# A low-rank, gathered FFN and mixer kernel: fewer heads of G before the steps, chunks moved to the end of a step, long matmuls in a row, stored masks

## Chip, cores and metric

One core of one Trainium2 chip runs the whole program. The metric is the device time of one execution in microseconds (us); lower is better.

## What is computed

x has 32 sequences of 128 rows and 2048 columns. Two residual steps follow each other:

```python
# step 1: low-rank adapter of each sequence, then one small FFN per head on permuted columns
t = (x @ B[a].T) @ A[a].T                 # rank 16, adapter a of the sequence
t = gelu(t[:, perm] per head @ up) @ down # 16 heads, 128 -> 512 -> 128
x = x + t[:, unperm]
# step 2: a mixer over the 128 rows (channels) of a sequence, then a dense layer
h = gelu(W_sess[s].T @ (x * cmask) + b_sess[s])      # 128 -> 256
y = (h.T @ W2 + b2) * tmask                          # 256 -> 128, tmask: column < length of the sequence
x = x + y @ dequant(qweight) * scale + bias
```

A[a] and `up` are folded: for each head, G = A_rows(head) x up(head) is made once for all 8 adapters, and the hidden product of a head is then (B x) times G. All products keep nearly f32 accuracy: operands are split into a high and a low part (two f32r parts, or three bf16 parts of G and of Bx), and partial products are added.

## The kernel before, in words

There are three stages.

**Stage 0 (the head)** makes two things. `weights(n)` (L740) makes G for heads 2n and 2n+1: `up_sb` is loaded by `load_up` (L421, 512 KB), the rows of A by 16 gathers on POOL (L570), TensorE multiplies (L747), ScalarE writes the bf16 high part (L965), VectorE the middle and low parts (L1237 to L1241), and three DMAs of 256 KB store them to `g_dram` (L968). There are 8 such pairs. `bx_chunk(g, c)` (L751) makes a quarter of Bx for group g of four sequences: 32 matmuls (L762) on 1 MB of xT that SyncE loads in two halves of 512 KB (`load_chunk`, L411). A half is loaded again only after its last use. Four chunks make a group; VectorE adds them up from PSUM (`bx_add`), splits the sum in three bf16 parts (`bx_parts`), and these are stored to DRAM and loaded back in another layout as `bxw` (`load_bx`, L441). `AHEAD = 2` groups are done in stage 0. `stage0_order` (L98) fixes the order on TensorE, ScalarE and VectorE. VectorE also makes small tables there (`tables`, L1182), and splits the session weights (`wsp`), which ScalarE stores to DRAM (L992). `enter_stage1` is a barrier of TensorE, ScalarE, VectorE and POOL.

**Stage 1** has 128 steps (4 quarters x 8 groups x 4 heads; a step is one head and one group) and 8 steps of drain. `step(i, k, group)` is written out for each engine, for eight steps at a time (`step_loop`, L83). It is a software pipeline. Step s holds, with the step whose item each part treats in brackets: hidden products in two halves of 8 short matmuls [s] (L793), the gelus of both halves, each computed twice (L999, L1001) and the low part (L1291) [s], the down product in two halves of 6 long matmuls [s-1] (L814), the sum x1 = xt + DN (L1349) [s-1], the turn of x1 (4 transposes, L880) [s-2], its split (L1057, L1337), the mixer product (6 long matmuls, L847) and its gelu [s-6], the product with W2 (6 long matmuls, L861) [s-7], b2 added by ScalarE (L1045), the mask by VectorE (L1306) and the turn of y (4 transposes, L828) [s-8], its copy and store. TensorE's order in a full step is: hidden 0, turn of x, down half 0, hidden 1, (a chunk), down half 1, turn of y, `load_adapters` in every fourth step (four register loads, L784), mixer product, W2 product. In the first 24 steps a chunk of a later group is made in each step; it shares PSUM bank TY with the turn of y. A step has 24 long matmuls (512 columns), 16 of 128 columns and 8 transposes.

POOL gathers the rows of x and of the session weights, scatters x1, and in quarter 0 picks columns of B for the next group (`pick_b`) and splits and stores Bx of later groups (`later_bx`, L621: 4 operations, 12 DMAs); at the end of each quarter it splits the next down weights (`down_parts`, L612). All of that stands in one order by hand (`iteration`, L650, one per group of four steps). SyncE's order is `iteration(j, par)` at L463: the chunks, then `load_bx`.

**Stage 2** is the dense layer: 3584 long matmuls (L932, L934).

Of the kernel before, what the change touches and what calls it, by code (L numbers as in the profile page):

```python
# [26 lines left out]
F32 = mybir.dt.float32  # L27
# [9 lines left out]
P = 128  # L37
# [5 lines left out]
GB = 4  # L43
# [10 lines left out]
AHEAD = 2  # L54
KC = NK // HQ
CREDIT = 1
BXS = 16 * 3 * GB
# [24 lines left out]

def step_loop(engine, body, tail):  # L83


    for k in range(UNROLL):
        body(0, k, k // HQ + AHEAD)
    with engine.Fori(1, (NG - AHEAD) // 2) as i:
        for k in range(UNROLL):
            body(i, k, 2 * i + (k // HQ + AHEAD))  # L90
    with engine.Fori((NG - AHEAD) // 2, LAST) as i:
        for k in range(UNROLL):
            body(i, k, None)
    for k in range(tail):
        body(LAST, k, None)


def stage0_order(chunk, select, weights):  # L98


    pairs = {2: (0, 1), 3: (2,), 4: (3, 4), 5: (5, 6), 6: (7,)}
    for n in range(AHEAD * HQ):
        chunk(n // HQ, n % HQ)
        for pair in pairs.get(n, ()):
            weights(pair)
        if select and n % HQ == HQ - 1:
            select(n // HQ)
# [8 lines left out]
def build(nc, xT, adown, bdown, up, down, w_sess, b_sess, w2, b2, qw, dense, perm, perm_row,  # L116
          adapter, session, chan_len, time_len, ident, expand, rows, out):
    with ExitStack() as top:
# [8 lines left out]
        bx_dram = nc.dram_tensor("bx_parts", [NG, P, GT], BF16).ap()  # L127
        ws_dram = nc.dram_tensor("ws_parts", [NS * C + 1, 2 * HID], F32).ap()
        y_dram = nc.dram_tensor("y_rows", [NIT, P, HQ, GT], F32).ap()
        x1_dram = nc.dram_tensor("x1_rows", [NG * D, GT], F32).ap()  # L130
        tot_dram = nc.dram_tensor("y_tot", [B * P], F32).ap()
# [18 lines left out]
        w_idx = sb(st01, "w_idx", [P, NIT, GB], I32)  # L150
        ad_v = sb(st01, "ad_v", [P, NIT + 1, GB], I32)
        time_f = sb(st01, "time_f", [P, B], F32)
        permrow_f = sb(st01, "permrow_f", [P, D], F16)
# [17 lines left out]
        s_apg = sem("a_rows_loaded")  # L171
# [23 lines left out]
        st0 = ExitStack()  # L195
        up_sb = sb(st0, "up_sb", [P, 2, 2, M], F32)
        arow = sb(st0, "arow", [P, NK, P], F32)
        acol = sb(st0, "acol", [P, 2, 2, P], F32)
        zrow = sb(st0, "zrow", [1, 2 * HID], F32)
        gpart = sb(st0, "gpart", [P, 2, 3, 2, M], BF16)  # L200
        grest = sb(st0, "grest", [P, 2, M], F32)
        cmask = sb(st0, "cmask", [P, B], F32)
        w_row = sb(st0, "w_row", [P, 2, B], F32)
        wraw = sb(st0, "wraw", [P, NS, HID], F32)
        wsp = sb(st0, "wsp", [P, NS, 2, HID], F32R)
        draw0 = sb(st0, "draw0", [P, HQ, MT * P], F32)
# [4 lines left out]
        tl_i = sb(st0, "tl_i", [P, B], I32)  # L211
        pr_i = sb(st0, "pr_i", [P, D], I32)
        bs_sb = sb(st0, "bs_sb", [P, 2, NS], F32)
        seq = sb(st0, "seq", [P, NS, B], F32)
        pmod = sb(st0, "pmod", [P, NK], I32)
        st0.close()
# [11 lines left out]
        yb = sb(st1, "y_biased", [P, 512], F32)  # L228
# [11 lines left out]
        bx_sb = sb(stb, "bx_sb", [P, C], F32)  # L240
# [3 lines left out]
        draw = sb(stc, "draw", [P, HQ, MT * P], F32)  # L244
        stc.close()
# [33 lines left out]
        s_yb = sem("y_bias_added")  # L279
# [18 lines left out]
        raw_a = sb(st2, "y_raw_a", [P, 6, GT], F32)  # L298
        sb(st2, "over_qraw", [P, 3, HD], I32)
        raw_b = sb(st2, "y_raw_b", [P, 2, GT], F32)  # L300
# [3 lines left out]
        y_raw = [raw_a[:, n, :] for n in range(6)] + [raw_b[:, n, :] for n in range(2)]  # L304
# [25 lines left out]

        block = top.enter_context(nc.Block())
        SMALL = 16 * 10
# [50 lines left out]
        def store_first_bx(eng, g):  # L383

            for b in range(GB):
                cols, rows_b = slice(b * C, (b + 1) * C), slice(32 * b, 32 * b + R)
                for copy in range(2):
                    eng.dma_start(bx_dram[g, 0:96, cols].rearrange("(x c r) t -> c r x t", x=3, c=2)[copy],
                                  bxp[rows_b, :, :]).then_inc(s_bst, 16)
                eng.dma_start(bx_dram[g, 96:128, cols].rearrange("(c r) t -> r c t", c=2),  # L390
                              bxp[rows_b, 0, :].rearrange("p (o t) -> p o t", o=1).broadcast_to([R, 2, C])).then_inc(s_bst, 16)
# [15 lines left out]
        def _(sp):  # L407
# [22 lines left out]

            for n in range(AHEAD * HQ):
                load_chunk(n // HQ, n % HQ)
                if n == 1:
                    load_down(0, draw0)
                    load_up(0)
                    load_up(1)
                elif 2 <= n:
                    load_up(n)


            def load_bx(g, par, free, stored):  # L441
                g = g if isinstance(g, int) else sp.snap(g)
                if not (isinstance(stored, int) and stored == 0):
                    wait(sp, s_bst1, stored)
                    sp.sem_inc(s_sp_seen, 1)
                wait(sp, s_u, free)
                sp.dma_start(bxw[:, par, :],
                             bx_dram[bass.ds(g, 1), :, :].rearrange("o p m -> (o p) m")).then_inc(s_bld1[par], 16)

            for q in range(NQ):  # L450
                for hq in range(HQ):
                    h = q * HQ + hq

                    wait(sp, s_u, 2 * (STEPS // NQ * q - HQ + 1 + hq) if q else 0)
                    if h % 2 == 0:
                        sp.wait_ge(s_gst[h // 2 % 2], 48 * (h // 4 + 1))
                    for rep in range(4):

                        parts, lo, n = ((0, 2), 2 * R * rep, 2 * R) if rep < 3 else ((2, 3), 6 * R, R)
# [1076 lines left out]
```

## Time and profile before

| | us |
|---|---|
| median of 3 runs (lowest, highest) | 2029.91 (2028.55, 2030.13) |
| the profiled execution, device time | 2028.25 |
| its span in the trace | 2026.3 |

| stretch of the trace | from, to | length |
|---|---|---|
| stage 0, up to the first hidden product | 0 to 117.6 | 117.6 |
| steps 0 to 7 | 117.6 to 174.6 | 57.0 |
| steps 8 to 25 (chunks in all but the last two) | 174.6 to 374.9 | 200.3 |
| steps 26 to 127 | 374.9 to 1138.1 | 763.2 |
| drain, and the way into stage 2 | 1138.1 to 1181.4 | 43.3 |
| stage 2 | 1181.4 to 2026.3 | 844.9 |

"T" below is the time at which the first hidden matmul of a step starts. An entry of the timeline is a start, a duration and a number of instructions that were merged; matmuls overlap, so the distance from one start to the next is what a matmul costs, and not its duration. All steps of one kind look alike to some hundredths of a us.

### The profile page before, as it was taken

To read this page: it belongs to the slowest core of one execution; us is meant where nothing else is said; L and a number is where in the kernel's file an instruction comes from. 1 tells how busy PE (TensorE), PEld (TensorE's weight loads), DVE (VectorE), ACT (ScalarE), POOL (GpSimd) and SP (SyncE) were. 2 spreads that over 40 slices of the span, in tenths; PEclk is the share of its full clock that TensorE was granted. 3 is DMA by queue.
4 is the path that set the end of the run, shared out by engine and by line. 5 is a ranking of instruction groups with operands and counts; after the bars stand their busy time and mean duration, and the time that the engine had idled before them with its cause. 6 is when DMAs were issued, how large, how long until landed. Compare 5 with 4: busy or idle time off the path is not lost. (4 is left out here: it accounts for less than half of the span.)

```text
span 2026.3 us, 37800 instructions
## 1 busy us (share of the span) xinstructions
PE 1857.7 (92%) x10784; PEld 1481.1 (73%) x10785; DVE 1440.1 (71%) x2064; ACT 1357.8 (67%) x1835; POOL 761.9 (38%) x813
## 2 busy tenths in 40 slices
PE   2458878999999999999999979999999999999996
PEld 1146656778888788877888758777888788878885
DVE  3445555788888888888888767988377836783677
ACT  1145556888888888888888745656565656566654
POOL 4227654575555656465546257201010100010001
PEclk9779999999999999999999989999999999999998
DMA  7976665674457545485445388768466845774675
GB/s 242 329 221 208 206 209 180 170 197 140 138 171 203 151 151 155 151 216 160 131 140 181 97 290 293 224 206 294 125 191 223 274 131 185 235 257 147 188 234 193
DMA packets 228985, 397.12 MB, mean 196 GB/s; under 512 B 26497, under 2 KB 104705, under 8 KB 226306
## 3 DMA queue, kind: packets, MB, share of 16 engines
q1 hardware_dynamic: 102000, 198.38, 32.1%
q0 software_dynamic: 48384, 152.87, 22.9%
q10 hardware_dynamic: 78482, 44.48, 7.6%
q8 instruction: 50, 0.82, 0.2%
q14 instruction: 69, 0.57, 0.1%
HBM read 285.52 MB, written 110.12 MB: 195 GB/s over the span
## 5 line engine op out<-in xcount | busy, mean ns | idle before, releaser
L932 PE MATMUL psum<-yh,qf 128*128 128x512 f32 x1792 | 701.0, 391 | 20.7 <-DVE yl L1409 12.4
L934 PE MATMUL psum<-yl,qf 128*128 128x512 f32 x1792 | 698.6, 390 | 0.0
L932 PEld LDWEIGHTS psum<-yh,qf 128*128 128x128 f32 x1792 | 337.2, 188 | 98.9 <-issue 13.8
L934 PEld LDWEIGHTS psum<-yl,qf 128*128 128x128 f32 x1792 | 337.2, 188 | 68.7
L814 PE MATMUL psum<-act_h,dwt 128*128 128x512 f32 x1024 | 345.3, 418 | 3.1 <-DVE act_l L1291 3.1
L1291 DVE TENSOR_TENSOR act_l<-act_raw,act_h 128x1024 fp32r<-128x1024 f32 x256 | 317.8, 1241 | 25.3 <-ACT act_raw L1001 25.3
L720 POOL DMA_DIRECT2D out<-out_rows x128 | 69.2, 540 | 667.1 <-DVE out_rows L1454 656.6
L1104 ACT ACTIVATE qf<-qi 128x1024 fp32r<-128x1024 int8 x160 | 171.5, 1072 | 179.5 <-PE psum L934 144.9
L999 ACT ACTIVATE act_h<-psum 128x1024 fp32r<-128x1024 f32 x256 | 265.0, 1035 | 17.6 <-PE psum L793 17.4
L1001 ACT ACTIVATE act_raw<-psum 128x1024 f32<-128x1024 f32 x256 | 266.8, 1042 | 0.0
L1306 DVE SCALAR_TENSOR_TENSOR y_masked<-permrow_f,time_f,y_biased 128x512 f32<-128x512 f32 (+1 forms) x128 | 98.7, 771 | 211.0 <-ACT y_biased L1045 211.0
L1030 ACT ACTIVATE act_raw<-psum,bias_v 128x512 f32<-128x512 f32 x256 | 162.1, 685 | 117.3 <-PE psum L847 113.4
L601 POOL DMA_INDIRECT x_rows<-xt,step_x_idx x128 | 144.9, 1132 | 243.7 <-DVE xt L1349 222.3
L814 PE MATMUL psum<-act_l,dwt 128*128 128x512 f32 x512 | 202.6, 396 | 0.0
L814 PEld LDWEIGHTS psum<-act_h,dwt 128*128 128x128 f32 x1024 | 174.0, 190 | 32.3 <-issue 4.9
L1409 DVE TENSOR_TENSOR yl<-y_sum,yh 128x512 fp32r<-128x512 f32 x160 | 122.5, 766 | 88.8 <-ACT yh L1121 88.5
L793 PEld LDWEIGHTS psum<-bxw,gw 112*128 x2048 | 117.0, 98 | 92.2 <-issue 91.3
L793 PE MATMUL psum<-bxw,gw 112*128 112x128 bf16 x2048 | 161.4, 221 | 22.2 <-DMA bxw<-bx_parts 19.5
L847 PE MATMUL psum<-x1c_h,ws 128*128 128x512 f32 x512 | 173.4, 420 | 7.5 <-issue 7.5
L584 POOL DMA_INDIRECT xt<-xT,step_x_idx x128 | 156.9, 1226 | 58.3 <-issue 31.9
L593 POOL DMA_INDIRECT ws<-ws_parts,step_w_idx x128 | 155.5, 1215 | 60.7 <-issue 37.6
L1317 DVE TENSOR_TENSOR mixer_l<-act_raw,mixer_h 128x1024 fp32r<-128x1024 f32 x128 | 159.3, 1245 | 4.4
(108 smaller groups left out, 2869.8 us busy)
## 6 DMA issues: line engine op xcount, KB each, us to landing
y_raw_a<-y_rows SPq DMA_DIRECT2D x288, 256.0 KB, 4.4
xch<-xT SPq DMA_DIRECT2D x64, 512.0 KB, 4.9
x1r<-x_rows SPq DMA_DIRECT2D x128, 256.0 KB, 4.8
out<-out_rows POOLq DMA_DIRECT2D x128, 256.0 KB, 4.4
y_rows<-y_turned ACTq DMA_DIRECT2D x120, 256.0 KB, 2.6
y_raw_b<-y_rows SPq DMA_DIRECT2D x96, 256.0 KB, 4.7
gw<-g_parts SPq DMA_DIRECT2D x48, 256.0 KB, 4.6
g_parts<-gpart ACTq DMA_DIRECT2D x24, 256.0 KB, 4.7
```

The lines of the kernel that those rows point to most:

```text
L584: nc.gpsimd.indirect_dma_start(xt[:, par, hq, :], None, xT[:], bass.IndirectOffsetOnAxis(ap=sx_idx[:, par, hq:hq + 1], axis=0)).then_inc(s ...
L793: mm = nc.tensor.matmul(u[:, m, b * C:(b + 1) * C], g_tile, bxw[0:KG, k // HQ, b * C:(b + 1) * C], start=True, stop=True)
L814: mm = nc.tensor.matmul(DN, dwt[:, hq, w, m, :], a[:, dn[1] % 2, m // 2, m % 2, :], start=(m == 0 and n == 0), stop=(m == MT - 1 and n == 2))
L847: mm = nc.tensor.matmul(u[:, x, :], ws[:, par, b, w, x * P:(x + 1) * P], a[:, par, b, :], start=(n == 0), stop=(n == 2))
L932: nc.tensor.matmul(psum[:, n, :], qf[:, x % QF, n * P:(n + 1) * P], yh[:, x % 4, :], start=first_mm, stop=False, skip_group_check=True)
L934: mm = nc.tensor.matmul(psum[:, n, :], qf[:, x % QF, n * P:(n + 1) * P], yl[:, x % 4, :], start=False, stop=kk == HK - 1, skip_group_check ...
L999: nc.scalar.activation(ah[:, k % 2, part, :, :], U[(k + part) % 2], ACT.Gelu)
L1001: nc.scalar.activation(raw[:, part, :, :], U[(k + part) % 2], ACT.Gelu).then_inc(s_gl, 1)
L1030: a = nc.scalar.activation(raw[:, 2, x, :], U[k % 2][:, x, :], ACT.Gelu, bias=bias_v[:, x, bass.ds(b, 1)])
L1104: nc.scalar.activation(qf[:, x % QF, :], qi[:, p, kk, :], ACT.Copy).then_inc(s_qf, 1)
L1291: v.tensor_tensor(al[:, par, slot, :, :], raw[:, slot, :, :], ah[:, par, slot, :, :].bitcast(F32), ALU.subtract).then_inc(done_sem, 1)
L1317: v.tensor_tensor(ml[:], raw[:, 2, :, :], mh[:].bitcast(F32), ALU.subtract).then_inc(s_gs1, 1)
```

## The change

- `EARLY = 8`: only the G of heads 0 to 7 (4 pairs) is made in stage 0. The other 8 heads are made in quarter 1, one in every fourth step, by one matmul of 512 columns (f32) into DN at the end of the step; VectorE copies it to SBUF, POOL splits it (`late_g`: two casts, two subtractions of 128x512), stores it with one DMA, and gathers the next rows of A.
- `AHEAD = 1`: one group of Bx in stage 0. The chunks of groups 1 to 7 are made in steps 0 to 25, at the end of a step after the W2 product, into DN instead of TY, after a wait for `s_x1`. Steps 0 and 1 make two chunks each.
- TensorE's order in a step is now: hidden 0, hidden 1, turn of x, turn of y, down half 0, mixer product, `load_adapters`, down half 1, W2 product, (chunk or late G).
- VectorE splits Bx of all groups. It is stored by 3 DMAs rather than 12, and loaded by 4 rather than 1. The stores of later groups are POOL's still, before the second scatter of the group.
- b2 and the mask: one VectorE operation reads YP in PSUM, adds b2 and multiplies with an int8 mask. The masks are made in one operation in stage 0, stored to DRAM (64 KB), and loaded by SyncE for four items at a time (256 KB, each group of four steps). ScalarE's b2 operation is gone.
- The session weights are split in step 1 (`split_w`) and stored in step 2 rather than in stage 0.
- VectorE's order in a step: mask, Bx, late G, W2 operands, low 0, low 1, split of x1, x1. ScalarE's: gelu 0, gelu 1, x1 copy, mixer gelu, y copy, y store.
- In the drain, the W2 operands alternate between two pairs of buffers.

The core of the diff:

```diff
-AHEAD = 2
+AHEAD = 1
+EARLY = 8
+LATE = H - EARLY
...
+def chunks_of(i, k):
+    if isinstance(i, int) and i == 0 and k < 2:
+        return [(1, 2 * k), (1, 2 * k + 1)]
+    g, c = (2 * i + 1, k + 2) if k < 2 else (2 * i + 2, k - 2) if k < 6 else (2 * i + 3, k - 6)
+    return [] if isinstance(i, int) and g >= NG else [(g, c)]
...
 def stage0_order(chunk, select, weights):
-    pairs = {2: (0, 1), 3: (2,), 4: (3, 4), 5: (5, 6), 6: (7,)}
...
+    chunk(0, 0)
+    weights(0)
+    chunk(0, 1)
+    weights(1)
+    chunk(0, 2)
+    chunk(0, 3)
+    if select:
+        select(0)
+    for pair in range(2, EARLY // 2):
+        weights(pair)
...
             def iteration(q, j, par):
...
+                if not (isinstance(j, int) and it == 0):
+                    load_mask(it - 1, 1 - par)
+                if q == 0:
+                    first, count = (HQ * (it + 1) + 2, HQ) if it else (HQ + 1, HQ + 1)
+                    for n in range(first, min(first + count, HQ * NG)):
+                        load_chunk(n // HQ, n % HQ)
+                if not (isinstance(j, int) and it == NIT - 1):
+                    last = isinstance(j, int) and j == NG // 2 - 1 and par == 1
+                    load_bx((2 * j + par + 1) % NG, 1 - par, 2 * HQ * it, 0 if q or last else BXS * (it + 1))
...
             def iteration(it, par, quad, q):
                 for hq in range(HQ):
+                    if q == 0 and hq == 1 and it + 1 < NG:
+                        later_bx(it + 1)
+                    if q == 0 and hq == 2 and it + 3 < NG:
+                        pick_b(it + 3, ids)
+                    if q == 0 and hq == 2 and it == 0:
+                        first_gather_w()
+                    if q == 1 and hq == 2:
+                        late_g(it - NG)
...
                     wait(pe, s_gl, 2 * s)
                     hidden(i, k, 0)
+                    if earlier(i, k, 7):
+                        pe.wait_ge(s_gl1, s - 6)
+                    hidden(i, k, 1)
                 if tx:
...
+                if now and ty:
+                    turn_y()
                 if dn:
                     down_half(0)
...
+                if m1:
+                    mixer_hidden()
+                if now and k % HQ == HQ // 2:
+                    load_adapters(2 * i + (k // HQ + 1), 1 - k // HQ)
                 if dn:
                     down_half(1)
...
+                if m2:
+                    mixer_out()
+                if chunks or late is not None:
+                    if dn:
+                        pe.wait_ge(s_x1, UNROLL * dn[0] + dn[1] + 1)
+                    for g, c in chunks:
+                        bx_chunk(g, c, chunk_parity(k))
+                if late is not None:
...
+                    nc.tensor.matmul(DN, larow[:, turn, :], lup[:, turn, :], start=True, stop=True).then_inc(s_lg, 1)
...
-                    dve.wait_ge(s_yb, v3 + 1)
+                    dve.wait_ge(s_mk[par], 16 * (ym_item[0] + 1))
+                    dve.wait_ge(s_m2, v3 + 1 + CREDIT)
                     wait(dve, s_ty, v3)
...
+                    v.scalar_tensor_tensor(ym[:], YP, b2_sb[:, 0:1], mask[:, par, ym_item[1] % GB, :], ALU.add, ALU.mult,
                                            accum_out=ysum[:, bass.ds(v3, 1)]).then_inc(s_ym, 1)
```

## Rows read from the trace of the kernel before

**Rows 1.** Busy (count) of PE, PEld, DVE, ACT, POOL; clock, DMA share, GB/s; a wait

```profile
0.00:117.60 117.60, 37.84 (x288) 16.98 (x289) 45.92 (x107) 11.39 (x10) 36.47 (x43) 0.80 0.88 286
...
374.90:1138.10 763.20, 759.23 (x4898) 608.46 (x4898) 630.98 (x816) 672.39 (x919) 435.71 (x383) 1.00 0.56 164
...
PE psum L793 <- DMA bxw<-bx_parts: 19.5, 1, 19.5
```

**Rows 2.** Timeline of stage 0: start, duration, engine, line, operation, tiles, [idle before]

```profile
25.61 0.70 DVE L1187 TENSOR_SCALAR x_idx<-perm_sb 128x16 int32<-128x16 int32 x8
...
38.13 0.29 DVE L1254 TENSOR_TENSOR bx_sb<-bx_sb,psum 128x128 f32<-128x128 f32 x1
...
42.56 1.02 ACT L965 ACTIVATE gpart<-psum 128x1024 bf16<-128x1024 f32 x1 [13.38 <-PE psum L747]
...
48.41 1.02 ACT L965 ACTIVATE gpart<-psum 128x1024 bf16<-128x1024 f32 x1 [4.82 <-issue]
```

**Rows 3.** Timeline of steps 3 and 4, where TensorE waits for x1

```profile
146.19 0.68 DVE L1349 TENSOR_TENSOR xt<-xt,psum 128x512 f32<-128x512 f32 x1
...
146.93 0.66 PE L880 MATMUL psum<-ident_sb,xt 128*128 128x128 f32 x4 [0.76 <-DVE xt L1349]
```

**Rows 4.** Timeline of TensorE in two chunk steps (T = 237.45 and 247.53)

```profile
240.32 1.08 PE L762 MATMUL psum<-xch,b_selected 128*32 128x128 f32 x32
...
254.40 0.63 PE L828 MATMUL psum<-ident_sb,y_masked 128*128 128x128 f32 x4 [1.33 <-DVE bx_sb L1254]
257.23 0.85 PE L847 MATMUL psum<-x1c_h,ws 128*128 128x512 f32 x2 [2.20 <-issue]
```

**Rows 5.** Register loads of TensorE, by source line, in a steady and in a chunk step

```profile
L784 PEldq TENSOR_LOAD <-ad_v x4: 297/299/311, 827.2 to 828.7; - x4
...
L784 PEldq TENSOR_LOAD <-ad_v x4: 299/381/738, 254.6 to 256.1; - x4
```

**Rows 6.** POOL around those chunk steps; landing of bxw (min/median/max); the page's xch line

```profile
238.72 0.56 POOL L580 COPY step_x_idx<-x_idx 128x4 int32<-128x4 int32 x1 [2.15 <-PE psum L880]
...
253.56 1.36 POOL L601 DMA_INDIRECT x_rows<-xt,step_x_idx  x1 [0.30 <-issue]
...
DMA to landing us min/median/max: 6.4/6.6/8.3
...
xch<-xT SPq DMA_DIRECT2D x64, 512.0 KB, 4.9
```

**Rows 7.** Timeline of a steady step on TensorE (T = 802.54)

```profile
802.54 0.62 PE L793 MATMUL psum<-bxw,gw 112*128 112x128 bf16 x8
803.00 0.60 PE L880 MATMUL psum<-ident_sb,xt 128*128 128x128 f32 x4
803.36 0.71 PE L814 MATMUL psum<-act_h,dwt 128*128 128x512 f32 x2
803.91 0.39 PE L814 MATMUL psum<-act_l,dwt 128*128 128x512 f32 x1
...
804.85 0.62 PE L793 MATMUL psum<-bxw,gw 112*128 112x128 bf16 x8
```

**Rows 8.** The same step on ScalarE and VectorE

```profile
802.74 0.69 ACT L1045 ACTIVATE y_biased<-psum,b_sb 128x512 f32<-128x512 f32 x1
...
804.23 1.03 ACT L1001 ACTIVATE act_raw<-psum 128x1024 f32<-128x1024 f32 x1
...
803.60 0.75 DVE L1306 SCALAR_TENSOR_TENSOR y_masked<-permrow_f,time_f,y_biased 128x512 f32<-128x512 f32 x1 [1.32 <-ACT y_biased L1045]
```

**Rows 9.** VectorE and POOL at the end of quarter 0, where POOL splits down weights

```profile
421.74 1.76 DVE L1315 CAST mixer_h<-act_raw 128x1024 fp32r<-128x1024 f32 x1
...
421.34 1.62 POOL L617 TENSOR_TENSOR dwt<-draw,dwt 128x512 fp32r<-128x512 f32 x1
```

**Rows 10.** Drain: a W2 operand cast that waits for the product before

```profile
1151.84 0.69 DVE L1315 CAST mixer_h<-act_raw 128x1024 fp32r<-128x1024 f32 x1 [1.15 <-PE psum L861]
```

**Rows 11.** The product that makes G in stage 0, grouped by line

```profile
L747 PE MATMUL psum<-up_sb,acol 128*128 128x512 f32 x32 | 25.0, 932 | 25.7 <-DMA up_sb<-up 11.6 <-DVE acol L1234 11.5 <-issue 2.6
```

More of the change, by code:

```diff
@@ L278, in build @@
         s_m2 = sem("y_product")
-        s_yb = sem("y_bias_added")
+        s_mst = sem("masks_stored")
+        s_mk = [sem(f"mask_loaded{n}") for n in range(2)]
+        s_mm = sem("masks_made")
         s_ym = sem("y_mask_applied")
@@ L753, in bx_chunk @@
                 n = HQ * g + c
-                wait(pe, s_bxa, n)
+                early = isinstance(g, int) and g <= AHEAD
+                wait(pe, s_bxa, n - 1 if early else n)
                 if c == 0:
@@ L795, in hidden, with step @@
                 mm.then_inc(s_u, 1)
-            def step(i, k, group):
+            def step(i, k, chunks, late, chunks_behind, late_behind):
                 s = UNROLL * i + k
@@ L855, in mixer_out @@
                     pe.wait_ge(s_gs1, v + 1)
-                    if not (ty and now):
-                        wait(pe, s_yb, v)
+                    wait(pe, s_ym, v)
                     n = 0
+                    high, low = mixer_operand(k, now)
                     for x in range(2):
-                        for w, a in ((w2h, mh), (w2l, mh), (w2h, ml)):
+                        for w, a in ((w2h, high), (w2l, high), (w2h, low)):
                             mm = nc.tensor.matmul(YP, w[:, x, :], a[:, x, :],
@@ L1001, in gelu, with step @@
                 nc.scalar.activation(raw[:, part, :, :], U[(k + part) % 2], ACT.Gelu).then_inc(s_gl, 1)
-            def step(i, k, group):
+            def step(i, k, chunks, late, chunks_behind, late_behind):
                 s = UNROLL * i + k
@@ L1292, in low, with step @@
                                 ah[:, par, slot, :, :].bitcast(F32), ALU.subtract).then_inc(done_sem, 1)
-            def step(i, k, group):
+            def step(i, k, chunks, late, chunks_behind, late_behind):
                 s = UNROLL * i + k
@@ L1331, in step @@
                     low(k % 2, 0, s_gs)
+                    if isinstance(i, int) and (i, k) == (0, 1):
+                        split_w()
+                        dve.wait_ge(s_wsp, 1)
+                    dve.wait_ge(s_gl, 2 * s + 2)
+                    low(k % 2, 1, s_gs)
+                if isinstance(i, int) and (i, k) == (0, 6):
+                    dve.wait_ge(s_wst, 48)
                 if tx:
@@ L1338, in step @@
                                     xch_[:, par, :, cols].bitcast(F32), ALU.subtract).then_inc(s_xl, 1)
-                if now and group is not None:
-                    dve.wait_ge(s_gl, 2 * s + 2)
-                    low(k % 2, 1, s_gs)
-                if group is not None:
-                    bx_add(group, k % HQ)
                 if dn:
@@ L1349, in step @@
                     v.tensor_tensor(xt[:, par, hq, :], xt[:, par, hq, :], DN, ALU.add).then_inc(s_x1, 1)
-                if now and group is None:
-                    dve.wait_ge(s_gl, 2 * s + 2)
-                    low(k % 2, 1, s_gs)
             step_loop(dve, step, 8)
```

556 lines of the change are left out of this document (296 added, 260 removed).

## Prediction

> **What bounds the kernel now.** I read the busy time by stretch first. From step 26 on TensorE is the limit: it is busy for 759.2 of 763.2 us at a granted clock of 1.00, with ScalarE at 672.4 and VectorE at 631.0 us [rows 1]. Stage 2, 844.9 us, is TensorE's too and isn't touched. Stage 0 is another matter: TensorE works for 37.8 of 117.6 us, and the DMA engines are at 0.88 with 286 GB/s. It ends in a wait of 19.5 us for bxw, behind queued transfers. So bytes set the length of stage 0. In the 24 chunk steps TensorE is held up twice: the turn of y waits for VectorE's addition of the chunk, 1.33 us in each step, because both use TY; and in every fourth step the mixer product starts 2.20 us late [rows 4]. That gap has no releaser in the trace, but the four register loads lie in it (254.6 to 256.1) [rows 5]; the six long matmuls after it run at the lower clock (a pair of the first form takes 0.85 where it takes 0.71 in a steady step) [rows 4, 7].
>
> **The change part by part,** against the profiled execution.
>
> *Stage 0.* By size it moved 286 GB/s x 117.6 = 33.6 MB. Gone or moved behind T0: four 1 MB chunks, 4 of 8 pairs (2 MB of `up`, 3 MB of G stores, 0.5 MB of A rows), 2 MB of ws stores, one of two gathers of x (1 MB), and 0.75 MB of perm rows: 13.3 MB. 20.3 MB are left, 71 us at 286 GB/s [rows 1]. The chain of operations gives less: the tables take 25.6 to 38.1 now, some 5 us of which (the ws split and the casts) leave, and without the chunk ahead of them they start near 12; the first pair then starts near 21 rather than 38; pairs follow 5.85 us apart [rows 2], with three chunks of some 5 us loading between them; the last pair's store, the mask store and the barrier come near 60. I take T0 = 66, between the two, bounds 56 and 80: **-51.6**.
>
> *Steps 0 to 7: 57.0 us now.* Steps 0 and 1 hold two chunks each, and the second can't be loaded before the first is used, 4.9 us a time [rows 6]. Step 1 also holds `split_w` between low 0 and low 1 on VectorE (some 3.5 us), and the chunk waits for x1 behind it. I take 10 and 17 us. In the steps after, x1 is the last thing on VectorE, behind low 1 and the split, and now the chunk waits for it, where today only the turn of the next step does [rows 3]. Low 1 needs gelu 1, which ends near T + 4.5; then 1.2 + 0.6 + 0.6 us of VectorE and 1.14 of chunk give a step of 8.05. Step 2 has ScalarE's three ws DMAs ahead of its gelus, 1.5 more. 10 + 17 + 9.5 + 5 x 8.05 = 76.8: **+19.8** (bounds +8 and +32).
>
> *Steps 8 to 25: 200.3 us now.* A chunk adds 1.14 us to TensorE: its 32 matmuls take 1.08 [rows 4], and a little at its ends. The waits for TY go, since the chunk is in DN and is added while TensorE does hidden products and turns. A step is then 7.33 (below) + 1.14 = 8.47; eighteen are 152.5. What is late next is bxw. POOL starts the gather of x of a group at T + 1.3 of step 4g+1 (238.72) and reaches the first scatter of the next group 14.8 us later (253.56) [rows 6]; behind that scatter come the three stores now, which is about 2.2 us into step 4g+3 of 8.47 us. With about 3 us for the small stores to land, an estimate below the 4.9 of half a chunk, four load issues of some 0.4 us on SyncE, and 4 to 6 us to land again (6.4 to 8.3 today, right behind a chunk [rows 6]), bxw is there 10 to 13 us into a step of 8.47. I take 2.5 us of stall for each of five groups, 12.5 us, bounds 0 and 30 (with the lower clock after it). Sum with the register loads (below, 1.5): 166.5, **-33.8**.
>
> *A steady step: 7.42 us now.* In it the first interval of a long block is 0.32 us (a merged pair of 0.71 less the 0.39 of one) and the others are 0.23 [rows 7]. Three long blocks follow short ones today, one tomorrow: two fewer, so at most 0.18 gained and at least 0. I take 0.09, because the last short one before a long block is followed sooner than others are: 7.33 us. The waits of the new order: (a) The turn of y needs the mask at T + 0.46 + 0.43 + 0.36 = 1.25 [rows 7]. The mask now follows the W2 product directly. ScalarE starts on that at 802.74, T + 0.2, today, and the mask takes 0.75 [rows 8]; it ends at T + 0.95 to 1.05 and is seen at 1.1, so it holds, with little to spare. A PSUM source isn't shown for this form; I take the same 0.75, bounds 0.68 and 0.95 (L1349 reads PSUM in 0.68 [rows 3]). (b) The mixer product needs gelu 0. Its second pass ends at 805.26, T + 2.7 [rows 8], and TensorE is there at T + 3.2. (c) `load_adapters` now stands behind that wait in TensorE's queue, and ahead of down half 1. Four loads begin 0.5 us apart, 1.9 us in all [rows 5]. From T + 2.7, with 0.3 to issue the mixer product, they end at T + 4.9, while the mixer product is done at T + 3.2 + 1.4 = 4.6. Today nothing waits in front of them for so long, and they are free. So I put 0.33 us on every fourth step, bounds 0 and 1. Beside (c) there's a rule: the Trainium skill ("DMA: Bandwidth & Descriptors", Latency and other measured facts) gives a tensor load a floor of about 600 ns. By that, four of them would end 1.2 us later and 30 such steps would cost 36 us more; the trace has 0.30 us for one, so the sum goes by the trace.
>
> *Steps 26 to 127: 763.2 us now,* that is 102 x 7.42 and 6.4 us in the steps where POOL splits down weights and the cast of the W2 operand takes 1.76 us instead of 0.69 [rows 9, 10]. New: 102 x 7.33 = 747.7, 25 x 0.33 = 8.3, the same 6.4, and the eight late heads. Each is a matmul of 0.93 us [rows 11] and a little around it; POOL's four operations (two of 1.6 us, two of 0.7 like those of rows 9) lie on VectorE's casts again, but VectorE has over 1 us to spare in a step. I take 1.1 each, 8.8, bounds 0.9 and 2.5. Sum 771.2: **+8.0**. The Trainium skill ("SBUF — State Buffer", SBUF: two separate sides) says that a GpSimd operation and a two-port VectorE operation lock each other out for a whole instruction. Rows 9 agree; by that rule a late head could block up to 4.6 us of casts, 2 to 3 us past the slack, and the eight cost 16 to 24 us instead of 8.8.
>
> *Drain.* The cast waits 1.15 us for the product before it [rows 10]; with two pairs of buffers gelu, cast and low remain, 3.35 us in place of 3.77, six times: **-2.5**.
>
> Sum: 2026.3 - 51.6 + 19.8 - 33.8 + 8.0 - 2.5 = 1966.2 of span, 1968.2 with the 1.95 us around it, and the profiled execution is 1.7 under the median: **1970 us**. So the head and the chunk steps carry the gain, and the row of 24 long matmuls gives back what the register loads take.
>
> **The rivals.**
> A. Nothing new waits: register loads and bxw are in time. 1970 - 9.8 - 12.5 = 1948. For it: queues run ahead of TensorE in the steady rows. Against: the wait in front of the loads, and POOL's 14.8 us.
> B. The transfers are late: more bytes in shorter steps (about 2.1 MB in 8.5 us, 250 GB/s, where these steps have some 190 now) delay chunks and bxw, and the lower clock follows each gap as at 257.23. 3 us more in each of five groups and 8 us in steps 0 to 7: 1993.
> C. The head doesn't shorten as said: the stores of G and their order, rather than bytes, set it, and T0 is near 90: 1994.
> D. Register loads take longer where POOL reads registers too (one took 0.74 [rows 5]): 1.1 us more in 30 steps, 2003.
> E. Slower than before: the mask. If reading PSUM and int8 made it long, the turn of y and all behind it would wait, in 120 steps. Over the slack of 0.15, each 0.1 us costs 12 us; the gain of 60 us is gone at 0.5 + 0.15 over the 0.75, that is a mask of 1.4 us or more; at 1.5 us it is 2042. No vector operation of 512 columns in the trace takes that long, save under POOL's lock.
>
> **How the numbers follow.** Forecast 0.46 (its own range 1956 to 1984), A 0.20, B 0.19, C 0.07, D 0.04, E 0.04. The range goes from just under A to beyond B and C, 1943 to 2000, and leaves out E, most of D and the tails. A measurement of this kernel tells 0.2% (4 us) from nothing: faster 0.95, same 0.01, slower 0.04.
>
> **What would show it.** T0 between 56 and 80. Steps of about 8 us from step 3 on, the chunk released by x1. In chunk steps no wait of the turn of y for bx_sb, but a wait of the first hidden product for bxw at steps 12, 16, 20, 24. Steady steps of 7.33, and in every fourth a gap of 0.3 us before down half 1 with no releaser. Eight steps 1 us longer in quarter 1. I am wrong if T0 is over 80, if the steady step differs from 7.33 by over 0.1, or if the turn of y waits for the mask.

## The result, and the profile after

The changed kernel takes **2023.0 us** (median of 20 runs, 2018.0 to 2033.3), the kernel before 2030.8 in the same series: a ratio of 0.9964, 95% interval 0.9954 to 0.9975. 1970 was forecast, with a range from 1943 to 2000. The head became as short as forecast, and most of the gain was given back in the steps behind it.

| stretch | before | forecast | after |
|---|---|---|---|
| stage 0 (T0) | 117.6 | 66.0 | 64.3 |
| steps 0 to 7 | 57.0 | 76.8 | 97.0 |
| steps 8 to 25 | 200.3 | 166.5 | 197.9 |
| steps 26 to 127 | 763.2 | 771.2 | 774.5 |
| drain, way into stage 2 | 43.3 | 40.8 | 43.1 |
| stage 2 | 844.9 | 844.9 | 844.3 |

The kernel after by stretch; columns as in [rows 1]:

```profile
0.00:64.30 64.30, 18.76 (x144) 8.69 (x146) 26.85 (x79) 7.17 (x6) 20.58 (x30) 0.82 0.84 248
64.30:161.30 97.00, 58.24 (x575) 44.50 (x575) 42.25 (x55) 36.86 (x43) 38.29 (x41) 0.76 0.72 229
161.30:359.20 197.90, 176.03 (x1441) 140.10 (x1442) 121.44 (x175) 108.32 (x144) 82.39 (x84) 0.92 0.64 195
359.20:1133.70 774.50, 762.18 (x4916) 629.52 (x4913) 659.20 (x827) 608.74 (x816) 477.76 (x432) 1.00 0.60 179
```

In both middle stretches TensorE is idle and its granted clock is below 1.00. What it waits for (us, times, longest), first steps 0 to 7, then steps 8 to 25:

```profile
PE psum L875 <- DMA xch<-xT: 19.6, 6, 7.5
...
PE psum L875 <- DVE xt L1461: 11.8, 6, 4.7
PE psum L906 <- DMA bxw<-bx_parts: 7.2, 1, 7.2
...
PE psum L906 <- DMA bxw<-bx_parts: 24.1, 5, 7.2
PE psum L875 <- DMA xch<-xT: 5.0, 6, 1.9
```

The 7.2 us ahead of step 8 stand in both views, because that hidden product ends in both windows. So TensorE waits for bxw six times: 7.2 us ahead of step 8, 16.9 us in four waits ahead of steps 12, 16, 20 and 24, and 5.3 us ahead of step 28, which is 29.4 us. (The 36.6 us in seven groups of two of the expectations below count the first wait twice.) Each wait also costs time behind it. Here is step 8, which starts behind one, and step 9, with the granted clock third from the right:

```profile
161.30:172.80 11.50, 11.50 (x81) 9.22 (x82) 4.49 (x6) 6.01 (x8) 0.71 (x1) 0.75 0.32 117
172.80:181.90 9.10, 9.10 (x85) 7.30 (x82) 6.62 (x11) 6.02 (x8) 2.91 (x4) 1.00 0.65 175
```

The five steps behind a wait (8, 12, 16, 20, 24) take 10.7 to 11.5 us where a plain chunk step takes 9.1, some 10 us in all.

**Why bxw is late.** The timeline of one group in the kernel after: POOL, then SyncE, then TensorE. The four steps begin at 251.5, 262.3, 271.4 and 281.3, the next group at 295.07.

```profile
261.63 0.96 POOL L698 DMA_INDIRECT x_rows<-xt,step_x_idx  x1 [15.07 <-DVE xt L1461]
267.00 1.06 POOL L677 COPY step_x_idx<-x_idx 128x4 int32<-128x4 int32 x1 [4.41 <-DMA x_rows<-xt,step_x_idx]
...
281.10 1.00 POOL L698 DMA_INDIRECT x_rows<-xt,step_x_idx  x1 [0.30 <-issue]
282.11 2.18 POOL L447 DMA_DIRECT2D bx_parts<-bxp  x3
...
289.18 1.96 SPq L503 DMA_DIRECT2D bxw<-bx_parts  x3
291.18 0.42 SPq L505 DMA_DIRECT2D bxw<-bx_parts  x1
...
289.63 1.08 PE L875 MATMUL psum<-xch,b_selected 128*32 128x128 f32 x32
295.07 2.26 PE L906 MATMUL psum<-bxw,gw 112*128 112x128 bf16 x16 [4.36 <-DMA bxw<-bx_parts]
297.18 1.09 PE L997 MATMUL psum<-ident_sb,xt 128*128 128x128 f32 x4
...
298.77 1.20 PE L931 MATMUL psum<-act_h,dwt 128*128 128x512 f32 x2
```

The last scatter of x1 must land (4.41) before POOL may gather the next rows. The eight gathers follow, then one scatter, and only then the three stores of Bx. After the wait the first long pair takes 1.20 where it takes 0.71 later: the granted clock was 0.50 from 297.1 to 300.0, its lower level.

**Why a chunk step takes 9.1 and not 8.47.** TensorE in a chunk step of the kernel after, from the chunk on:

```profile
261.31 1.08 PE L875 MATMUL psum<-xch,b_selected 128*32 128x128 f32 x32
262.32 1.70 PE L906 MATMUL psum<-bxw,gw 112*128 112x128 bf16 x16
263.92 0.63 PE L997 MATMUL psum<-ident_sb,xt 128*128 128x128 f32 x4
```

The 16 hidden matmuls take 1.60 us from start to start. In a steady step they take 0.90, and the mask is in time for the turn of y:

```profile
839.49 1.07 PE L906 MATMUL psum<-bxw,gw 112*128 112x128 bf16 x16
...
839.79 0.75 DVE L1405 SCALAR_TENSOR_TENSOR y_masked<-psum,b_sb,time_mask 128x512 f32<-128x512 f32 x1 [0.69 <-PE psum L975]
...
840.39 0.60 PE L997 MATMUL psum<-ident_sb,xt 128*128 128x128 f32 x4
...
840.83 0.60 PE L942 MATMUL psum<-ident_sb,y_masked 128*128 128x128 f32 x4
```

### The profile page after: what moved, and what is told of

It is laid out like the page before. It is cut to its first block and busy times, and to the rows that moved or that the text cites. A ratio compares the mean times of both kernels' runs of the same rounds, so it can differ in the third digit from the quotient of the medians.

```text
span 2021.1 us, 37556 instructions
## 1 busy us (share of the span) xinstructions
PE 1860.4 (92%) x10784; PEld 1516.5 (75%) x10785; DVE 1467.3 (73%) x2078; ACT 1272.5 (63%) x1703; POOL 763.6 (38%) x778
## 5 line engine op out<-in xcount | busy, mean ns | idle before, releaser
L1046 PEld LDWEIGHTS psum<-yh,qf 128*128 128x128 f32 x1792 | 337.7, 188 | 96.5 <-issue 13.3
L1390 DVE TENSOR_TENSOR act_l<-act_raw,act_h 128x1024 fp32r<-128x1024 f32 x256 | 322.6, 1265 | 113.5 <-ACT act_raw L1108 112.5
L931 PE MATMUL psum<-act_h,dwt 128*128 128x512 f32 x1024 | 335.2, 409 | 0.0
L931 PEld LDWEIGHTS psum<-act_h,dwt 128*128 128x128 f32 x1024 | 185.3, 192 | 34.8 <-issue 3.6
L906 PE MATMUL psum<-bxw,gw 112*128 112x128 bf16 x2048 | 161.4, 226 | 44.5 <-DMA bxw<-bx_parts 29.4
L906 PEld LDWEIGHTS psum<-bxw,gw 112*128 x2048 | 130.8, 99 | 90.3 <-issue 80.7
L681 POOL DMA_INDIRECT xt<-xT,step_x_idx x128 | 144.5, 1129 | 56.8 <-issue 30.3
L961 PE MATMUL psum<-x1c_h,ws 128*128 128x512 f32 x512 | 159.9, 393 | 3.9 <-ACT act_raw L1108 3.9
L1405 DVE SCALAR_TENSOR_TENSOR y_masked<-psum,b_sb,time_mask 128x512 f32<-128x512 f32 x128 | 96.0, 750 | 80.6 <-PE psum L975 63.5
```

Source lines behind the costliest of these rows:

```text
L906: mm = nc.tensor.matmul(u[:, m, b * C:(b + 1) * C], g_tile, bxw[0:KG, k // HQ, b * C:(b + 1) * C], start=True, stop=True)
L931: mm = nc.tensor.matmul(DN, dwt[:, hq, w, m, :], a[:, dn[1] % 2, m // 2, m % 2, :], start=(m == 0 and n == 0), stop=(m == MT - 1 and n == 2))
L961: mm = nc.tensor.matmul(u[:, x, :], ws[:, par, b, w, x * P:(x + 1) * P], a[:, par, b, :], start=(n == 0), stop=(n == 2))
L1046: nc.tensor.matmul(psum[:, n, :], qf[:, x % QF, n * P:(n + 1) * P], yh[:, x % 4, :], start=first_mm, stop=False, skip_group_check=True)
L1390: v.tensor_tensor(al[:, par, slot, :, :], raw[:, slot, :, :], ah[:, par, slot, :, :].bitcast(F32), ALU.subtract).then_inc(done_sem, 1)
```

## Experiments

Each is an edit of the kernel after unless it says otherwise. Lengths are of the profiled execution, one for each kernel. Behind the start of step 127, where none of these edits reaches, those executions took 892.2 to 901.3 us, so a few us between medians of four runs say little. The start of step 26 in the trace is then the better measure of what an edit did to the steps before it.

| label | median, us | ratio to before | steps 0-7 | steps 8-25 |
|---|---|---|---|---|
| (after) | 2023.0 | 0.9964 | 97.0 | 197.9 |
| e1 | 1997.9 | 0.983 (0.980 to 0.985) | 91.9 | 176.1 |
| e2 | 2023.9 | 0.997 (0.994 to 1.000) | 101.5 | 198.9 |
| e3 = e1 + e2 | 1969.8 | 0.970 (0.966 to 0.974) | 85.8 | 159.7 |
| e4 | 2024.5 | 0.999 (0.996 to 1.001) | 99.6 | 196.7 |
| e5 | 2078.2 | 1.023 (1.020 to 1.026) | 102.5 | 203.0 |
| e12 | 2044.4 | 1.007 (1.005 to 1.009) | 103.4 | 196.8 |
| e7 | 2024.5 | 0.997 (0.994 to 1.000) | 94.3 | 195.7 |
| e8 | 2020.2 | 0.994 (0.992 to 0.996) | 93.7 | 198.3 |
| e11 | 2005.7 | 0.988 (0.987 to 0.990) | 88.8 | 183.1 |
| e9 = e1+e2+e7+e8 | 1963.0 | 0.966 (0.963 to 0.969) | 82.5 | 160.2 |
| e10 | **1960.6** | 0.967 (0.963 to 0.970) | 79.0 | 159.6 |
| e14 | 1961.8 | 0.968 (0.965 to 0.971) | 78.8 | 158.9 |
| e15 | 1962.6 | 0.969 (0.966 to 0.973) | 82.0 | 159.3 |
| e13 | 1988.8 | 0.980 (0.978 to 0.982) | 82.1 | 159.8 |

### The way of bxw, and the emptied queue (e1, e2, e3)

e1: the stores of Bx move from POOL's order to ScalarE's, behind the gelus of the step.

```diff
-                    if q == 0 and hq == 1 and it + 1 < NG:
-                        later_bx(it + 1)
...
+                if chunks_behind and chunks_behind[-1][1] == HQ - 1:
+                    g = chunks_behind[-1][0]
+                    act.wait_ge(s_bsp, g + 1)
...
+                    for x in range(3):
+                        act.dma_start(bx_dram[bass.ds(g, 1), x, :, :].rearrange("o r (b t) -> (o b) r t", b=GB),
+                                      bxp[:, x, :]).then_inc(s_bst1, 16)
```

> The changed kernel with one edit: the three stores of Bx of a later group are issued by ScalarE in the step that splits it (behind its second gelu), and no longer by POOL behind a gather of x, a gather of ws and a scatter. Theory 1: POOL's place is what makes bxw late (stores at 282.1 for parts that were ready near 273, loads at 289.2, TensorE until 295.1). Then the waits of the hidden products for bxw (36.6 us in seven groups, and slow matmuls behind each) fall under 8 us, and the time to 1975 to 1990 us. Rival: SyncE's order (four loads behind a chunk that waits for its buffer) and slow landings make it late; then waits of 4 us per group stay and the time is over 2010 us.

The waits for bxw fell from 29.4 us in six to 2.7 in two, and the time by 25 us. Theory 1 had the cause, but the time is 8 us above its range: its sum had counted 7.2 us of waits twice, and in steps 29 to 32 of the trace TensorE waits 8.1 us for late stores of y. ScalarE issues the stores early in step 4g+2:

```profile
254.57 1.03 ACT L1107 ACTIVATE act_raw<-psum 128x1024 f32<-128x1024 f32 x1
254.99 0.59 ACTq L1166 DMA_DIRECT2D bx_parts<-bxp  x1
```

Of this move the Trainium skill ("DMA: Bandwidth & Descriptors", Issuing engines are not separate DMA queues) says that issuing from several engines only saves the time that the sequencer takes to initiate a DMA, which is usually small relative to the DMA itself. The trace agrees as far as that goes: three issues took 2.2 us on POOL. The 25 us aren't that time, though. They are the work that stood ahead of the stores in POOL's order (a wait for a landing, eight gathers, a scatter), of which the sentence doesn't speak.

e2: the chunk and the late head stand right behind the hidden products, and VectorE adds the chunk in the same step.

```diff
                     hidden(i, k, 1)
+                if chunks or late is not None:
+                    if tx:
+                        pe.wait_ge(s_x1, UNROLL * tx[0] + tx[1] + 1)
+                    for g, c in chunks:
+                        bx_chunk(g, c, chunk_parity(k))
...
-                if chunks or late is not None:
-                    if dn:
-                        pe.wait_ge(s_x1, UNROLL * dn[0] + dn[1] + 1)
-                    for g, c in chunks:
-                        bx_chunk(g, c, chunk_parity(k))
```

> The changed kernel with the chunk (and the late head's product) right behind the two hidden products of its step, where DN is long free, rather than at the end behind a wait for x1. VectorE adds it in the same step. Theory 1: the wait for x1 at the end keeps TensorE's instruction queue empty, so that the 16 hidden products after it are issue-bound: 1.60 us instead of 0.90. Then the block is back at 0.9 and a chunk step without other waits takes 8.4 us, not 9.1; late steps lose 0.3 to 0.7 too. In the time I expect less than the sum of 20 us, since POOL's chain for bxw isn't shortened and the wait for bxw grows by part of it: 2003 to 2018 us. Rival: the block is slow because of the clock or of its operands, and stays at 1.6 us; time within 4 us of the changed kernel's.

The step was mended and the time was not: 2023.9, where 2003 to 2018 was expected. TensorE in a chunk step of e2:

```profile
268.25 1.07 PE L906 MATMUL psum<-bxw,gw 112*128 112x128 bf16 x16
269.25 1.08 PE L875 MATMUL psum<-xch,b_selected 128*32 128x128 f32 x32
270.26 0.66 PE L1007 MATMUL psum<-ident_sb,xt 128*128 128x128 f32 x4
```

The hidden block is back at 1.00, at the same granted clock of 1.00 as in the slow steps, so neither the clock nor the operands made it slow. The edit takes both the wait for x1 and the 32 short matmuls of the chunk from in front of it. That the wait alone is enough for part of it shows behind the late heads of the kernel after, where one product follows the wait: the block takes 1.41 us in step 34 and 1.37 in step 42, and 0.90 in the same steps of e2. That the wait leaves TensorE's queue empty, so that the short matmuls run at the pace at which it fills, fits this, but no run shows the queue. A chunk step takes 8.43, the 8.47 of the forecast. But the waits for bxw grew from 29.4 us in six to 36.3 in seven (not the 46.8 of the next expectation, which again counts one twice), and four steps still took 44. That suggested a ring, whose length POOL sets (bxw, down product, x1, scatter, gathers, stores, bxw): what TensorE saves in a step it waits at bxw.

> The stores of the later Bx by ScalarE and the chunk right behind the hidden products, together. Theory 1 (two causes in a ring): a group of four steps takes the longer of TensorE's own work and of the way bxw -> down -> x1 -> scatter -> POOL's gathers -> stores -> bxw. In the kernel after the way set it (44 us for four steps, with a stall of 5 to 7), so the chunk at the start only made the stall longer (plain chunk steps 8.44 in place of 9.1, but bxw stalls 46.8 in place of 36.6 us). With the way cut by ScalarE's stores, the 0.66 us of each chunk step must come back as time: steps 8 to 25 near 18 x 8.44 + 5 for transfers = 157 to 163 us, against 173 in the kernel with ScalarE's stores alone, and a time of 1978 to 1990 us. Rival (the chunk transfers set the length of these steps, whoever stores): the wait for xch grows by what the chunk step loses, steps 8 to 25 stay at 170 to 175 and the time at 1994 to 2002.

The ring is shown. Alone the edits gave 25 us and nothing, together 53. Steps 8 to 25 took 159.7 us, and no step in them waited for bxw. The kernel runs in 1969.8 us, better than theory 1 said, because steps 0 to 7 gained too (85.8 us, 91.9 in e1). That this is the 1970 of the forecast is a coincidence: 9 us more than forecast in steps 0 to 7, 7 less in steps 8 to 25.

### Steps 0 to 7 (e4, e7, e8, e9, e11, e10, e14, e15)

TensorE in steps 0 and 1 of the kernel after:

```profile
64.30 2.16 PE L906 MATMUL psum<-bxw,gw 112*128 112x128 bf16 x16 [15.05 <-issue]
73.92 1.08 PE L875 MATMUL psum<-xch,b_selected 128*32 128x128 f32 x16 [7.46 <-DMA xch<-xT]
75.74 1.08 PE L875 MATMUL psum<-xch,b_selected 128*32 128x128 f32 x16 [0.74 <-DMA xch<-xT]
80.66 2.27 PE L875 MATMUL psum<-xch,b_selected 128*32 128x128 f32 x32 [3.83 <-DMA xch<-xT]
92.51 1.93 PE L875 MATMUL psum<-xch,b_selected 128*32 128x128 f32 x32 [4.68 <-DVE xt L1461]
101.46 1.08 PE L875 MATMUL psum<-xch,b_selected 128*32 128x128 f32 x16 [7.02 <-DMA xch<-xT]
```

e4 issues the mask store ahead of stage 0's products on ScalarE.

> The changed kernel with the store of the masks ahead of the first pair on ScalarE's queue, so that the barrier into stage 1 doesn't wait for it behind the stores of G (ScalarE passes it at 76.5, TensorE's first product was at 64.3). Theory 1: steps 0 and 1 are set by the chunks' loads (7.5, 0.7, 3.8 and 7.0 us of waits for xch) and by the ws split in step 1, so 0 to 4 us are won: 2019 to 2023 us. Rival: the barrier is on the path with its 11 us: 2012 us.

Step 0 took 20.5 us (18.6 after), and the time is 2024.5: ScalarE's barrier holds nothing up, and nothing was won.

e7 moves one line of SyncE, `load_chunk(1, 0)`, ahead of `load_g(0)`.

> The changed kernel with the load of the first chunk of group 1 issued by SP ahead of the loads of the G blocks, not behind them. Theory 1 (steps 0 to 7 are long because each chunk's transfer begins late, one half tile at a time): the wait of 7.5 us for the chunk in step 0 goes, the next chunk's transfers begin earlier by as much, step 0 falls from 18.6 to 10 to 13 us; the first hidden product comes later by at most 3 us: 2015 to 2020 us. Rival (steps 0 to 7 are bound by the bytes, 24 MB in 105 us at 232 GB/s in the mean, and by the work on VectorE): what step 0 gives comes back as a longer step 1 or 2, step 8 begins where it did, and the time stays within 3 us of the changed kernel's 2023.

In the time the rival held, but what step 0 gave (it took 16.4) didn't come back in step 1 (20.8, and 20.9 after). It was paid ahead: T0 came 4.8 us later, since its bxw is behind the chunk now, and step 8 began at 163.4 (161.3 after).

e8 moves `split_w()` from between the two low parts of step 1 to the end of step 0.

> The changed kernel with the split of w on VectorE at the end of step 0, not in the middle of step 1. Theory 1: in step 1 the split (87.05 to 89.5 us in the trace of after) stands ahead of the low part of the gelu and of the residual add, for which the chunk waits 4.7 us; without it step 1 falls by 2.5 to 4 us, and 2019 to 2021 us is the time. Rival: step 1 is set by the chunk transfer (7 us of wait on xch at its end), the wait moves there, and the time is that of the changed kernel (2021 to 2025).

Theory 1: step 1 fell from 20.9 to 17.5 us, and step 26 began 4.0 us earlier. The time fell by 3, between medians whose runs overlap.

> All four: ScalarE stores the later Bx, the chunk stands behind the hidden products, the first chunk of group 1 is loaded ahead of the G blocks, the split of w stands in step 0. Theory 1 (the causes add up): 4 to 10 us less than the kernel with the first two, so 1970 to 1984 us. Rival (bytes bind steps 0 to 7): the same as that kernel within 3 us.

The time is 6.8 us under e3, within the 4 to 10 of theory 1, but not by its causes. Step 26 begins at 308.1 us in e9 and at 308.5 in e3: steps 0 to 7 gained 3.2, T0 came 2.3 later, and steps 8 to 25 took 0.5 more. Up to there the rival holds. The difference between the two traces lies behind: e9 is 12.3 us shorter in steps 29 to 32 and gives 4.5 back later. Step 32 takes 15.9 us in e3 and 7.3 in e9, because ScalarE waits there for a store of y:

```profile
362.94 0.60 ACT L1127 ACTIVATE y_turned<-psum 128x512 f32<-128x512 f32 x1 [7.81 <-DMA y_rows<-y_turned]
```

That step takes 14.6 us in e8 too, with a wait of 6.9 us for such a store, and 7.3 in e4, e7 and e10. Why the store lands late in some of them stays open.

> The changed kernel, in which each chunk transfer of groups 1 to 7 brings only half of its bytes (256 KB in place of 512); the products run as before, on a half tile that is partly old, so Bx of these groups is not that of the reference. Theory 1 (steps 0 to 2, 47.8 us, are bound by bytes and by the landing of one half tile after the other): the waits for xch (25 us in steps 0 to 25) fall to under 10, steps 0 and 1 become 8 to 14 us shorter together, and steps 8 to 25, which the way of bxw sets, change by under 5 us: 2005 to 2015 us. Rival (issue order, VectorE and the wait for x1 set these steps): under 5 us in all, 2018 to 2024.

The time is in theory 1's range, but not for its reason. Steps 0 and 1 fell by 3.4 us only; in steps 8 to 25 14.8 went, where under 5 was expected, and the waits for bxw fell from 29.4 to 18.5 us. So bytes lengthen the ring (a likely way is that scatter, gathers, stores and loads of bxw land behind chunks), and the first chunk isn't late by its own bytes: TensorE waits 6.6 us for it, and 7.5 after.

e10 is e9 with the mask store and the load of w ahead of the first G stores (`prepare(0)`). e14 is e10 with POOL's `gather_x(1, 1, 2)` behind the first scatter; e15 also has `load_g(2)` and `load_g(3)` behind the second chunk load.

> The kernel of the four moves, with the load of w and the store of the masks issued by ScalarE at about 26 us, ahead of the first stores of G, not at the end of the head. Theory 1 (from 30 to 80 us the DMA engines are full, so every byte that is issued there pushes the chunk of step 0 back): 1 MB less at some 300 GB/s takes 3 to 4 us off step 0 (19.2 us), the barrier of ScalarE is passed earlier, and what is added between 20 and 30 us falls where the DMA share is 0.58: 1956 to 1961 us beside 1963. Rival (w delays the G stores behind it and the first hidden product comes as much later as step 0 becomes shorter): 1962 to 1966 us.

> The kernel with w loaded early, with GpSimd's gather of the rows of x for item 1 (1 MB) put behind the first scatter of x1, not at the start of step 0. Theory 1 (the wait of 10 us for the chunk in step 0 is a full set of DMA engines, share 1.0 from 65 to 80 us, with the transfers for later steps ahead of it): 1 MB less there at 225 to 300 GB/s lets the chunk come 3 to 4 us earlier, step 0 falls from 16.5 to 12.5 to 14 us, and the time to 1955 to 1959. Rival (the chunk's own way, single buffered and issued behind the G blocks, sets it, whatever else is in flight): step 0 stays within 1 us, the time within 3 us of 1960.6.

> The same, and SP's loads of the G blocks of heads 2 and 3 (8 transfers, 1.8 MB, used in steps 2 and 3) put behind the load of the second chunk of step 0. Theory 1 (full DMA engines, and SP's issue of 4.7 us ahead of the chunks): 6 to 10 us less in step 0 than with w alone early, of which some returns as a wait for the G block in step 2: 1949 to 1957 us. Rival (what is moved comes back in steps 1 and 2, which then wait for the chunk or for G as long as step 0 did): within 3 us of 1960.6.

Step 0 took 19.2 (e9), 16.5 (e10), 13.3 (e14) and 9.9 us (e15): each transfer taken away from it shortened it by its share, as theory 1 said. Steps 0 to 7 took 82.5, 79.0, 78.8 and 82.0, and step 26 began at 308.1, 304.5, 304.4 and 307.4. So w, moved to where the DMA engines had room (a share of 0.53 from 20 to 30 us in the kernel after), is the only gain. The 2.4 us between the medians don't carry that, as their runs overlap; the 3.6 us at step 26 do, in one trace each. What was moved within these steps came back, and in their times e14 and e15 went as the rival said. TensorE in e15:

```profile
73.39 1.08 PE L876 MATMUL psum<-xch,b_selected 128*32 128x128 f32 x16 [3.31 <-DMA xch<-xT]
...
86.81 2.29 PE L876 MATMUL psum<-xch,b_selected 128*32 128x128 f32 x32 [8.90 <-DMA xch<-xT]
```

The wait has moved from the first chunk to the third. What is common to all these kernels is the sum of transfers, which is an argument and not a test. The part by part split of what is left of it (79.0 us for e10, against 67.4 if all eight were plain chunk steps) wasn't tried.

### The row of 24 long matmuls, and the register loads (e5, e12, e13)

e5 puts `hidden(i, k, 1)` back between down half 0 and the mixer product; e12 is e5 with `turn_y()` behind it.

> The changed kernel with the second half of the hidden products back between the first down half and the mixer product: 6 long, 8 short, then 18 long matmuls instead of 24 in a row. Theory 1: a change from short to long costs TensorE about 0.1 us a step, so a steady step goes from 7.28 to 7.37 and the time grows by 9 to 12 us, to about 2033. Rival: rows of 24 cost the same as two shorter ones, and what made 7.42 into 7.28 lies elsewhere (the turn of y ahead of the down product): within 3 us of the changed kernel's.

Both theories missed: +55 us. TensorE's weight loads for the turn of y wait for the mask, and there are two hidden blocks, each with a gap of 0.26 us in front of its weight loads (the kernel after has one such gap in a step):

```profile
876.35 0.62 PE L906 MATMUL psum<-bxw,gw 112*128 112x128 bf16 x8
...
877.49 0.42 PEld L942 LDWEIGHTS psum<-ident_sb,y_masked 128*128 128x128 f32 x4 [0.18 <-DVE y_masked L1406]
...
879.36 0.45 PEld L906 LDWEIGHTS psum<-bxw,gw 112*128 x8 [0.27 <-issue]
```

> The second up product again between the halves of down (as in the run in which it was put back, 2078 us), and the turn of y put behind it. Theory 1 (with the second up product moved back TensorE has only 8 hidden matmuls and the turn of x to cover the 0.75 us mask operation, so the turn of y waits for it in each of 128 steps): with the turn of y later the wait is covered again, the steady step goes from 7.65 to 7.35 to 7.45 us, and the time is 2035 to 2050 us. Rival (the split of the hidden block itself costs it, by gelu and its low parts that come later for the next down): the steady step stays at 7.6 to 7.7 and the time over 2065.

Theory 1 held. The steady step is 7.28 us after, 7.65 to 7.75 in e5 and 7.35 in e12. So some 0.3 us of e5's loss is the mask, which the second hidden block covers, and 0.07 the block that stands alone. Without the moved product the rest of the change is slower than the kernel before, with the turn of y where the kernel after has it (e5, by 2.3%) and later (e12, by 0.7%).

e13 is e10 with `load_adapters` ahead of `turn_y`.

> The same as the kernel with w loaded early, and the four register loads of every fourth step right behind the hidden products and the chunk, ahead of the turn of y, not ahead of the second half of down. Theory 1 (TensorE's queue takes them where it would wait for the mask operation anyway): the 0.07 to 0.14 us of every fourth steady step goes, 2 to 4 us less than the kernel without it. Rival (the loads stall TensorE wherever they stand, or hold up the dynamic addresses): within 2 us of it or slower.

The rival held, and more than that: 28 us slower. Every fourth step takes 8.3 to 8.6 us, not 7.4:

```profile
778.36 1.07 PE L905 MATMUL psum<-bxw,gw 112*128 112x128 bf16 x16
779.27 0.61 PE L1006 MATMUL psum<-ident_sb,xt 128*128 128x128 f32 x4
781.02 0.63 PE L941 MATMUL psum<-ident_sb,y_masked 128*128 128x128 f32 x4 [1.15 <-issue]
```

The loads are as long as ever (0.31 us in the median). Behind long matmuls they are hidden, behind short ones they aren't.

## Why the prediction was right and wrong

The span is 54.9 us over the forecast of 1966.2: 20.2 in steps 0 to 7, 31.4 in steps 8 to 25, 3.3 in steps 26 to 127, 2.3 in the drain, less 1.7 in stage 0 and 0.6 in stage 2. The steps that failed are the landing time of a chunk load, the price and the number of the stalls for bxw, and the cover of the chunk step. None of the three signs of being wrong that the forecast names came up, since they look at T0, the steady step and the mask, which held.

- **T0 = 66: right**, 64.3, but with some luck. It was put between two limits, and the first of them was off: stage 0 moved 248 GB/s x 64.3 us = 15.9 MB, not 20.3. TensorE's last 15.1 us of idle time there have no releaser, so what sets T0 isn't shown.
- **Steps 0 to 7, 76.8: wrong by 20.2.** Step 0 was put at 10 and took 18.6, step 1 at 17 and took 20.9. The failed step is "4.9 us a time" for a chunk load [rows 6]: that is the median of all 64 loads, and it was used where the forecast itself had just moved transfers to. The halves of the first chunk, issued at 62.1 and 62.5, landed 11.7 us later. The trace of the kernel before had such landings: 16.2 and 17.7 us for the two halves issued at 97.8 and 98.2, where the DMA share was 1.05. The wait for the first chunk alone was 7.5 us, and e14 and e15 show whose transfers it waited for. Steps 2 to 6 were right in their sum (41.6 against 41.7). Step 7 took 15.9, with a wait for bxw of 7.2 that was put at nothing: the forecast has no stall ahead of step 8, and none ahead of step 28.
- **The chunk step, 8.47: the term was right and its cover was missed.** e2 and e3 show 8.43. The wait for x1 in front of the chunk was seen, but not that the 16 hidden matmuls behind it then take 1.60 instead of 0.90: 18 x 0.64 = 11.5 us.
- **bxw, 12.5 us in five stalls of 2.5: 16.9 in four of 4.2**, some 10 us of steps at the lower clock behind stalls, which the sum put at nothing, and 5.0 us of waits for chunks. Up to the stores the walk was right, 19.8 us from T of step 4g+1 where 19.1 was put. Its inside was not: the gathers began 3.4 us later, as the last scatter must land first. Behind it three issues took 2.2 us that weren't counted, the landing with SyncE's wait 4.9 where 3 was put, and the four load issues 2.4 where 1.6: 32.8 us in all against 27 to 30. And it was priced as a stall added to a step, though it is a ring: rival B had the mechanism (late chunks and bxw, and the lower clock behind each gap), at 23 us where 55 were missing.
- **Steady step, 7.33: right**, 7.28. The mask takes 0.75 from PSUM with an int8 mask and ends at T + 1.05, as put; the turn of y doesn't wait, so rival E fell. Its cover is what the moved product is worth: e5.
- **Steps 26 to 127, 771.2: 774.5.** The wait of 5.3 us ahead of step 28 and 3.0 more in that step weren't counted; the steady steps and the register loads gave some of it back.
- **Register loads, 0.33 in every fourth step: too much**, 0.07 to 0.16 (rival D fell). One load takes 0.298 us after, so the Trainium skill's floor of about 600 ns ("DMA: Bandwidth & Descriptors", Latency and other measured facts) isn't borne out.
- **Late heads, 1.1 us each: too little, inside the bounds.** The first three of the eight steps took 9.0 to 9.8, the others 8.13, and each next step 0.2 to 0.5 more than 7.28 (0.1 of it register loads): some 1.5 each, 12 us. The lock of the Trainium skill ("SBUF — State Buffer", SBUF: two separate sides), by which the forecast got 2 to 3, didn't show in that size.
- **Drain, -2.5: wrong**, it stayed (43.3 and 43.1). The 3.35 us of the forecast hold from every second W2 product to the next only (1146.53 to 1149.88); the ones between are up to 4.2 apart, and the mean of six is 3.79, where it was 3.77. In the long ones the gelu waits, 2.17 us, for a mixer product that TensorE issues behind a turn of y and its W2 product, and the turn of y waits for the mask (0.82). The second pair of buffers took away one wait, and this one was behind it.

## What to carry to other kernels

A step that is moved to another place puts its DMA issues behind all that its engine has queued there: walk the whole way from the store back to the store of the group before, waits for landings among it, and see whether it closes a ring, because then no saving on the bottleneck engine shows until the ring is cut. A landing time holds for the load at which it was read. In these runs short dynamically addressed matmuls, and register loads, cost least with long matmuls ahead of them in TensorE's queue, and most behind a wait or behind short ones. A difference of a few us between two times is only the edit's if the traces show it where the edit is.

## What the runs showed of the hardware

- With the same full DMA engines the rate differs by two. e15 by stretch (the last two columns are DMA share and GB/s):

```profile
80.00:85.00 5.00, 0.00 (x0) 0.00 (x0) 2.24 (x1) 0.86 (x1) 0.00 (x0) 0.50 1.00 212
...
105.00:110.00 5.00, 2.79 (x8) 1.93 (x9) 2.41 (x3) 1.61 (x3) 2.59 (x3) 0.74 1.07 404
```

  In the first the G blocks of heads 2 and 3 are loaded. Their small pieces are a likely cause; that was argued, not tried.
- The same four register loads (0.3 us each) cost 0.1 us behind long matmuls (e10) and 1.0 to 1.3 us behind short ones (e13).
- A landing time goes with the load: a half chunk (512 KB) landed 11.7 us after its issue at 62.1 us in the kernel after, and in 5.6 us in the median of six issued from there to 83.0.
